# Layer 0's attention of a four-layer transformer: its side chain, its projections and the next group's stream at other places

### Which function is being tuned?

```python
q, k, v = jnp.einsum('bsx,xMnd->Mbnsd', x, qkv)           # 16 heads of 64
a = jnp.einsum('bnsd,bntd->bnst', q, k) * q.shape[-1] ** (-0.5)
cum = jnp.cumsum(rpe_bias[:, :s], axis=-1)
rel = jnp.arange(s)[:, None] - jnp.arange(s)[None, :]
bias = jnp.where(rel >= 0, cum[:, jnp.clip(rel, 0)], PAD) # causal
a = jax.nn.softmax(a + bias, axis=-1)
mix = jnp.einsum('bnst,bntd->bnsd', a, v)
return jnp.einsum('bnsd,ndx->bsx', mix, out_w)
...
x = _layernorm(x + _L0_attn_ref(x, ...))
gates = jax.nn.softmax(xt @ wg, axis=-1)                  # routing of the feed-forward block
expert_idx = jnp.argmax(gates, axis=-1)
locations = jnp.cumsum(mask1, axis=0) - 1.0               # place in the expert's queue
slot = expert_idx.astype(jnp.int32) * C + jnp.clip(pos, 0, C - 1)
```

### Which lines change?

Four things change in layer 0's groups. The statistics and the inverse root of the side chain stand ahead of VectorE's first eviction (`side.vector(dve, -1)`) where they stood in steps 0 and 1; the later links of the side chain move up by one or two steps, and two of them, which read PSUM after TensorE has made the logits and the counts, stand at the end of a step (`late`). The projections are given out as 2 ahead, then 4, 4, 4, 2, 2, 1, 1, 1, 1, 1, 1. The next group's stream is copied to `x_tok` by GpSimd in step 5, transposed to bank 7 in step 13 and evicted by ScalarE to `xT` in step 14; the residual is read from `x_all`, and `take_x` stands only ahead of the first group. The last group stands behind the loop, which covers groups 1 to 6.

```diff
--- before.py
+++ after.py
@@ -411,10 +411,10 @@
-        Side = namedtuple("Side", "tensor vector scalar gpsimd before_values before_out step6 step7")
+        Side = namedtuple("Side", "tensor vector late scalar gpsimd before_values before_out step6 step7")
         def attention(tag, keys_of, v_col, causal, wo, row_scale=None, bias=None, items=(), lead=0, during=(), rope=None,
-                      q_by=None, k_by=None, v_by=None, side=None):
+                      q_by=None, k_by=None, v_by=None, side=None, residual=None):
@@ -631,12 +631,14 @@
                         dve.wait_ge(made, t + 1)
                         dve.tensor_tensor(r_tok[:, t, :], bank[(7, 0, 1, 2)[t]][:, 0:P], base[:, t, :], ALU.add)
-                    base = x_tok[:, :, :]
+                    base = x_tok[:, :, :] if residual is None else residual
                     if bias is not None:
                         dve.tensor_tensor(acc[:, :, :], x_tok[:, :, :],
                                           bias.unsqueeze(1).broadcast_to([P, NT, P]), ALU.add).then_inc(biased, 1)
                         dve.wait_ge(biased, 1)
                         base = acc[:, :, :]
+                    if side is not None:
+                        side.vector(dve, -1)
                     for n in range(lead):
                         if not on_act(n):
                             take_item(n)
@@ -657,6 +659,8 @@
                             copy_out(i - 3)
                         for n in todo:
                             take_item(n)
+                        if side is not None:
+                            side.late(dve, i)
                         if i >= n_it + 2 and i - n_it - 2 < SC:
                             add_out(i - n_it - 2)
                     for t in range(SC, NT):
@@ -1126,9 +1130,12 @@
                     pool.wait_ge(ready, 1)
                     fetch(pool)
-        def norm_and_route0(group):
-
-
+        def l0_side(behind, ahead):
+
+
+
+            group = behind
+            norm = behind is not None
             n = NT * NE
             (lg, mx, ex, sm, eq, rk, best, hot, use, loc, pos, base, over, g_, wr) = [tiny[:, k, :] for k in range(15)]
             t3 = lambda ap: v3(ap, NT)
@@ -1138,113 +1145,137 @@
                 return col(ap).unsqueeze(2).broadcast_to([P, NT, NE])
             stat_done, mean_done, norm_step, x_done = bsem("s0_stat"), bsem("s0_mean"), bsem("s0_norm"), bsem("s0_x")
             turned, xt_done, kept = bsem("s0_turned"), bsem("s0_xt"), bsem("s0_kept")
-            logits, shifted, exped, picked, counted = (bsem("s0_logits"), bsem("s0_shifted"), bsem("s0_exped"),
-                                                       bsem("s0_picked"), bsem("s0_counted"))
-            placed, step_s = bsem("s0_placed"), bsem("s0_step")
+            logits, shifted, exped, picked, counted, fetched_counts = (bsem("s0_logits"), bsem("s0_shifted"), bsem("s0_exped"),
+                                                                       bsem("s0_picked"), bsem("s0_counted"), bsem("s0_fetched"))
+            placed, step_s, x_next_in, next_turned, next_xt = (bsem("s0_placed"), bsem("s0_step"), bsem("s0_next"), bsem("s0_nturned"),
+                                                               bsem("s0_nxt"))
             upto, ones = W("const", "upto"), W("const", "ones")
-            counts = {}
+            chains = {}
             def before_values(pe, j):
-                if j == 0:
-                    pe.wait_ge(xt_done, 1)
+                if norm and j == 0:
+                    pe.wait_ge(shifted, 1)
+                if norm and j == 3:
+                    pe.wait_ge(fetched_counts, 1)
             def before_out(pe):
-                pass
+                if ahead is not None:
+                    pe.wait_ge(next_xt, 1)
             def tensor(pe, i):
-                if i == 3:
+                if norm and i == 1:
                     pe.wait_ge(x_done, NT)
                     for t in range(NT):
                         last = nc.tensor.transpose(bank[6][:, t * P:(t + 1) * P], to_put[:, t, :], ident)
                     last.then_inc(turned, 1)
-                if i == 4:
-                    for t in range(NT):
-                        last = nc.tensor.matmul(bank[6][:, 256 + t * NE:256 + (t + 1) * NE], xT2[:, t * P:(t + 1) * P],
+                if norm and i == 2:
+                    pe.wait_ge(xt_done, 1)
+                    for t in range(NT):
+                        last = nc.tensor.matmul(bank[6][:, t * NE:(t + 1) * NE], xT2[:, t * P:(t + 1) * P],
                                                 W("first", "wg"), start=True, stop=True)
                     last.then_inc(logits, 1)
-                if i == 7:
+                if norm and i == 6:
                     pe.wait_ge(picked, 1)
                     nc.tensor.matmul(bank[6][:, 256:256 + n], upto, hot, start=True, stop=False)
                     for u in range(1, NT):
                         nc.tensor.matmul(bank[6][:, 256 + u * NE:256 + n], ones, hot[:, 0:n - u * NE], start=False, stop=u == NT - 1)
                     nc.tensor.matmul(bank[6][:, 320:320 + n], ones, hot, start=True, stop=True).then_inc(counted, 1)
+                if ahead is not None and i == 13:
+                    pe.wait_ge(x_next_in, 1)
+                    for t in range(NT):
+                        last = nc.tensor.transpose(bank[7][:, t * P:(t + 1) * P], x_tok[:, t, :], ident)
+                    last.then_inc(next_turned, 1)
             def vector(dve, i):
-                if i == 0:
-                    counts["norm"], counts["step"] = Chain(dve, norm_step), Chain(dve, step_s)
+                if not norm:
+                    return
+                if i == -1:
+                    norm_chain, chains["step"] = Chain(dve, norm_step), Chain(dve, step_s)
                     for t in range(NT):
                         dve.bn_stats(stats[:, t, :], r_tok[:, t, :]).then_inc(stat_done, 1)
                     for t in range(NT):
                         dve.wait_ge(stat_done, t + 1)
                         dve.bn_aggr(mv[:, t, :], stats[:, t, :]).then_inc(mean_done, 1)
-                norm, step = counts["norm"], counts["step"]
-                if i == 1:
                     dve.wait_ge(mean_done, NT)
-                    norm(dve.tensor_scalar(var_e[:, 0:NT], mv[:, 0:NT, 1], LN_EPS, None, ALU.add))
-                    rsqrt(dve, norm, var_e[:, 0:NT], rstd[:, 0:NT], newton[:, 0:NT])
-                if i == 2:
+                    norm_chain(dve.tensor_scalar(var_e[:, 0:NT], mv[:, 0:NT, 1], LN_EPS, None, ALU.add))
+                    rsqrt(dve, norm_chain, var_e[:, 0:NT], rstd[:, 0:NT], newton[:, 0:NT])
+                step = chains["step"]
+                if i == 0:
                     dve.wait_ge(put, 16 * NT * (group + 1))
                     for t in range(NT):
                         dve.tensor_scalar(to_put[:, t, :], r_tok[:, t, :], mv[:, t, 0:1], rstd[:, t:t + 1],
                                           ALU.subtract, ALU.mult).then_inc(x_done, 1)
                 if i == 4:
-                    dve.wait_ge(logits, 1)
-                    lgp = t3(bank[6][:, 256:256 + n])
-                    step(dve.tensor_reduce(col(mx), lgp, op=ALU.max, axis=AX))
-                    dve.tensor_tensor(t3(lg), lgp, spread(mx), ALU.subtract).then_inc(shifted, 1)
-                if i == 5:
                     dve.wait_ge(exped, 1)
                     step(dve.tensor_reduce(col(sm), t3(ex), op=ALU.add, axis=AX))
                     step(dve.tensor_reduce(col(best), t3(ex), op=ALU.max, axis=AX))
                     step(dve.reciprocal(col(g_), col(sm)))
                     step(dve.tensor_tensor(gate0[:, bass.ts(group, NT)], col(g_), col(best), ALU.mult))
                     step(dve.tensor_tensor(t3(eq), t3(ex), spread(best), ALU.is_equal))
-                if i == 6:
+                if i == 5:
                     step(dve.tensor_tensor(t3(rk), t3(eq), W("const", "desc8").unsqueeze(1).broadcast_to([P, NT, NE]), ALU.mult))
                     step(dve.tensor_reduce(col(use), t3(rk), op=ALU.max, axis=AX))
                     dve.tensor_tensor(t3(hot), t3(rk), spread(use), ALU.is_equal).then_inc(picked, 1)
+                if i == 6:
+                    dve.wait_ge(counted, 1)
                 if i == 7:
+                    step(dve.tensor_tensor(taken[:, :], taken[:, :], eq[:, 0:NE], ALU.add))
+                    step(dve.tensor_tensor(loc, loc, hot, ALU.mult))
+                    step(dve.tensor_reduce(col(pos), t3(loc), op=ALU.add, axis=AX))
+                    step(dve.tensor_tensor(t3(base), t3(hot), W("const", "slot0").unsqueeze(1).broadcast_to([P, NT, NE]), ALU.mult))
+                if i == 8:
+                    step(dve.tensor_reduce(col(use), t3(base), op=ALU.add, axis=AX))
+                    step(dve.tensor_scalar(col(over), col(pos), float(CAP), None, ALU.is_gt))
```

(83 more changed lines are left out.)

### What does the profiler show before the change?

One profiled execution on the slowest core, in us unless ns is written; L12 is line 12 of the kernel. 1 busy time (PEld: TensorE's weight loads), 2 busy tenths in 40 slices (PEclk: granted clock), 3 DMA queues, 4 the chain that ended last, 5 costly groups with the idle time before them and its releaser, 6 DMA issues. The chain is left out here.

```text
span 4365.3 us, 67132 instructions
## 1 busy us (share of the span) xinstructions
PE 3201.5 (73%) x22126; PEld 2039.6 (47%) x22126; DVE 2678.4 (61%) x8367; ACT 1890.4 (43%) x5232; POOL 1028.6 (24%) x1265
## 2 busy tenths in 40 slices
PE   5888888567888888876686766777767667667656
PEld 3554555334555555553443444434445445445444
DVE  4756666136666665664566555656666767767666
ACT  1644554124445444443233332333356555645635
POOL 1433443034334443320000000000022112213203
PEclk9999999779999999997787787878889788888878
DMA  2000000210000000000000000000000000000000
GB/s 93 3 4 3 3 5 3 101 49 4 3 4 4 2 4 4 4 1 37 1 0 0 0 0 0 0 0 0 1 4 1 4 4 1 4 4 1 4 4 4
DMA packets 21407, 39.96 MB, mean 9 GB/s; under 512 B 2172, under 2 KB 16541, under 8 KB 19928
## 3 DMA queue, kind: packets, MB, share of 16 engines
q1 hardware_dynamic: 18792, 31.82, 2.1%
q0 software_dynamic: 2304, 4.37, 0.4%
HBM read 27.86 MB, written 8.68 MB: 8 GB/s over the span
## 5 line engine op out<-in xcount | busy, mean ns | idle before, releaser
L682 POOL TENSOR_TENSOR prob<-prob,rsum 128x512 f32<-128x512 f32 x512 | 521.8, 1040 | 828.4 <-DVE rsum L617 827.3
L530 PE MATMUL banks<-probT,bigC 128*64 128x256 f32 (+1 forms) x3072 | 396.2, 378 | 150.5 <-DVE probT L628 80.4
L492 PE MATMUL banks<-bigB,bigA 64*128 64x256 f32 (+1 forms) x3072 | 416.7, 393 | 78.5 <-ACT prob L718 32.4
L604 DVE TENSOR_REDUCE nmax<-banks 128x4 f32<-128x1024 f32 x256 | 313.3, 1224 | 126.2 <-PE banks L492 125.9
L530 PEld LDWEIGHTS banks<-probT,bigC 128*64 128x64 f32 x3072 | 199.2, 138 | 335.2 <-ACT probT L739 194.3
L492 PEld LDWEIGHTS banks<-bigB,bigA 64*128 64x128 f32 x3072 | 258.2, 196 | 203.7 <-issue 65.6
L718 ACT ACTIVATE prob<-banks,nmax,tiny 128x256 f32<-128x256 f32 x512 | 284.2, 565 | 70.2 <-DVE nmax L611 66.1
L739 ACT ACTIVATE probT<-banks 128x512 f32<-128x512 f32 (+1 forms) x384 | 213.8, 557 | 186.7 <-PE banks L509 186.4
L718 ACT ACTIVATE prob<-banks,nmax 128x256 f32<-128x256 f32 x512 | 237.9, 477 | 123.7 <-DVE nmax L604 123.6
L628 DVE COPY probT<-banks 128x512 f32<-128x512 f32 (+1 forms) x384 | 246.7, 642 | 48.5 <-PE banks L509 42.5
L509 PEld LDWEIGHTS banks<-w_const,prob 64*128 64x128 f32 x5632 | 212.3, 142 | 116.8 <-issue 95.6
(11 more groups left out here) (465 smaller groups left out, 6642.4 us busy)
## 6 DMA issues: line engine op xcount, KB each, us to landing
home_l<-in_l1f SPq DMA_DIRECT2D x1, 2321.5 KB, 12.8
bigA<-in_l0f SPq DMA_DIRECT2D x4, 578.0 KB, 4.0
bigB<-in_l0f SPq DMA_DIRECT2D x4, 578.0 KB, 5.7
home_l<-in_l2f SPq DMA_DIRECT2D x1, 2312.0 KB, 9.9
home_l0a<-in_l3a SPq DMA_DIRECT2D x1, 2120.0 KB, 10.2
home_l0a<-in_l0a SPq DMA_DIRECT2D x1, 2048.0 KB, 10.2
slots<-prob SPq DMA_DIRECT2D x2, 1024.0 KB, 6.9
bigC<-rpe_rows SPq DMA_DIRECT2D x1, 2048.0 KB, 7.7
```

Of the source, the lines that this page charges most:

```text
L492: mm = nc.tensor.matmul(bank[2 * (i % 2) + e][:, qc * S:qc * S + keys[qc]], bigA[half(e), c, b * S + qc * P:b * S + qc * P + P], keys_of(c ...
L530: mm = nc.tensor.matmul(bank[6][half(e), q0:S], bigC[:, b * SC + kc, v_col(2 * c + e):v_col(2 * c + e) + HD], probT[:, i % 2, e, kc * S:kc ...
L604: reduced = dve.tensor_reduce(nmax[:, i, :, :], banks[:, 2 * (i % 2):2 * (i % 2) + 2, :] .rearrange("p e (q t) -> p e q t", q=SC), op=ALU. ...
L682: pool.tensor_tensor(v, v, rsum[:, i, e, :].unsqueeze(2).broadcast_to([P, SC, S]), ALU.mult)\
```

### How fast was the old version?

| | before |
|---|---|
| median of 3 runs | 4382.55 us (4374.87 to 4385.07) |
| profiled execution | 4367.12 us, span 4365.3 us |
| TensorE matmul / weight load busy | 73% / 47% |
| VectorE, ScalarE, GpSimd busy | 61%, 43%, 24% |
| mean granted TensorE clock | 0.865 |
| eight groups of layer 0's attention | about 72 to 750 us of the span |
| 155.50 to 236.50 us (second group, first pass of the loop) | 81.00 us, TensorE busy 69.22, VectorE 55.64, granted clock 1.00 |
| 236.50 to 325.00 us (third group, behind a loop edge, and its tail) | 88.50 us, TensorE busy 73.78, VectorE 55.76, granted clock 0.92 |
| 238.00 to 254.00 us (start of the third group) | granted clock 0.57 |

### Faster or slower?

The kernel now needs 0.68% less time.

| | before | after |
|---|---|---|
| median | 4382.9 us (4374.87 to 4385.07, 4 runs) | 4351.59 us (4348.18 to 4354.4, 4 runs) |
| ratio of times | | 0.9932, 95% interval 0.9914 to 0.9949 |
| profiled execution | 4367.12 us | 4353.78 us |
| granted clock, whole span | 0.865 | 0.863 |

The change made the kernel 0.7% faster, 31 us by the medians. Where time went is therefore told by the traces, and that part of the 31 us which they do not hold is left open.

A forecast was written before the change was run, and what follows sets the result against it. Layer 0's groups were taken as bound in turn by the group boundary, TensorE and VectorE. Gains of 16, 7, 10 and 5 us sum to 38 us off 4382.55, predicting 4345 us, range 4322 to 4369.

The forecast's parts named there:

- The boundary between groups: Layer 0's group starts: stream copy, transposes and eviction move into the previous group; net 2.3 us, seven times: 16 us gained.
- The chain ahead of the first key: Layer 0's group starts: about 4.1 us of statistics and inverse root against 3.8 us of slow projections; 0.3 us given back.
- The side chain taken out of step 1: Layer 0: TensorE's 1.29 us wait for a key goes; counted as 1 us gained, seven times: 7 us.
- The spread projections: Layer 0: three projections per group move from steps 5 to 7 to 8 to 10; 1.4 us, seven times: 10 us gained.
- The feared fullness of VectorE: Rival in layer 0's later steps: VectorE holds them, eight lengthen by 0.5 us each; 4390 us; 0.05 for slower.
- The last group out of the loop: End of layer 0's loop: one edge with its slow clock goes, an estimated 5 us gained.

### Why the time came out inside the forecast, and which steps failed

**What the runs add up to.** The whole kernel went from 4382.9 to 4351.6 us (ratio 0.9932, 0.9914 to 0.9949). Layer 0's attention went from 676.8 to 670.9 us in the traces, and the runs split this into three: taking the next group's stream inside the attention block and the last group out of the loop, without the rest, brought it to 635.2 us (-41.6 us); spreading the projections over eleven steps as well brought it to 627.0 us (-8.2 us); beginning the side chain ahead of the first projections, and moving its links, brought it back to 670.9 us (+43.9 us). Outside layer 0, layer 1 became 9.8 us shorter, the stretch between the layers 2.6 us longer, and the rest 0.7 us shorter in all. The main cause of the smallness of the gain is the side chain's new place: with it alone undone the kernel took 4308.0 us (ratio 0.9842, 0.9825 to 0.9858). In the traces the largest single part of what was gained net is the placement of layer 1's instructions, 9.8 of 13.8 us. The time landed in the forecast range since large errors cancelled.

**The boundary between groups, forecast at 2.3 us per group: mis-sized.** The forecast kept the 3.93 us of VectorE's idle time at a loop edge, and TensorE's slow clock behind it, as fixed costs of the edge. With the stream part alone VectorE was as late as before (4.00 us idle ahead of the first key), but TensorE does not share that lateness: it began its projections 1.7 us after the group's last product and worked while VectorE was still away. Its idle time at the edge fell from 6.9 us, with the stream's transposes inside it, to two waits of 1.72 and 1.48 us, and the clock that had fallen to 0.57 of full over the next 16 us stayed at 1.00: four records of the first projections took 1.98 us, not 3.75. From the first projection of a group to that of the next the loop then took 80.2 us in place of 87.3 us (401.2 and 436.4 us for five groups), a gain of about 7 us per group where 2.6 were counted for the stream. In layer 0 the slow clock came and went with TensorE's idle time at the edge, and most of that idle time hung on VectorE's copy. A short wait alone did not always keep the clock: at the edges of layer 1's loop ten records took 7.61 us behind a wait of 2.10 us in one kernel and 4.56 us behind 2.35 us in another.

**The chain ahead of the first key, forecast at 0.3 us per group: the step that failed.** The forecast set 4.1 us of chain against 3.8 us of projections at the slow clock and let both begin together. They do not. TensorE begins at 237.55 and has made the key by about 239.5; VectorE begins at 240.11, stops a second time for 1.78 us, and evicts the key at 244.96. So chain, late start and second gap lie in a row on the path: TensorE waits 6.17 us, and its clock falls after it (0.79 granted from 238 to 254 us, against 1.00 with the chain where it was). From the first projection to the first pair's reciprocals (of the sums of its softmax) it takes about 17.0 us, with the chain put back about 10.0 us; five groups behind loop edges took 434.2 us against 396.1 us. At the two places with no edge ahead of them (the second and the last group) both gaps of VectorE are missing, and the same stretch costs only 1 us more than with the chain put back (10.4 and 10.2 us against 9.3 and 9.4). Summed over the second to eighth groups, these starts make 37.0 of the 43.9 us. Evicting the first key ahead of the chain, with all else as changed, brought layer 0 to 657.5 us: 13.4 of the 43.9 us.

**The side chain taken out of step 1, forecast at -1 us per group: the direction was right, the total not.** The wait of 1.29 us for a key in step 1 did go, and from the first to the last reciprocals a group in the loop took 52.8 to 53.8 us with the new chain against 54.5 us with the old (both with spread projections), 8.6 us less over the seven groups. That cannot pay for 7 us at each group's start.

**The groups' ends, which the forecast left out: +14.0 us.** From a group's last reciprocals to the next group's first projection (for the last group, to the statistics behind it) it took 14.7 to 14.9 us with the chain put back and 15.9 to 18.5 us with it in its new place. The seven ends add up to 14.0 of the 43.9 us (the first group, which has no side chain, adds 1.5). The forecast counted only links of the chain that move up, but the stores of the routed tokens begin one step later than before. The last of them takes GpSimd from 308.37 to 309.38 in the third group, and TensorE then waits 0.92 us for GpSimd's normalisation ahead of the transposes at 311.36; with the chain put back the last store stood one step earlier, and TensorE did not wait for GpSimd there. In the fourth, sixth and eighth group TensorE also ran slow behind that wait (0.82 granted from 737 to 752 us). No run moved the stores alone, so this cause is read from the traces and not shown by an experiment.

**The spread projections, forecast at -10 us: about right.** By the traces they saved 8.2 us beside the old side chain and 13.5 us beside the new one (6.4 us by the medians). TensorE's busy time in a late stretch of 22 us rose from 16.28 to 18.57 us, and VectorE's, at 20.11 us before, was 17.35 us. The feared fullness of VectorE there did not eat the gain.

**The last group out of the loop, forecast at -5 us: mis-sized.** Its start cost 10.8 us before, from projection to first reciprocals, and 9.4 us with the stream part alone, while its neighbours inside the loop then took 9.8 to 10.2 us. Once the stream is inside, an edge costs under 1 us, so there was no 5 us left to save.

**Layer 1, not in the forecast: -9.8 us.** No work in it was changed. TensorE's wait ahead of the first projection at its loop's edges was 5.4 to 5.8 us, four times, before; after the change the first was 6.35 us and the other three 2.2 to 2.4 us. The cause is where the loop's instructions lie. With 216 idle instructions put ahead of layer 1 in the kernel before, which puts the loop at the same place modulo 256 as in the changed kernel, all four waits were 2.10 us and layer 1 took 1089.2 us in place of 1101.2; with 129 of them in the changed kernel the waits were 5.5 to 5.9 us again and layer 1 took 1102.4 us in place of 1091.4. The instruction packets of one queue, 16.4 KB each, followed each time: from the first loop edge on layer 1 had 35 before and none with the first shift, 7 after and 35 with the second. Over the whole kernel that queue went from 149 to 50 and from 63 to 154, but most of this is layer 3's loop, where 62 packets fewer left the time as it was (1252.3 us with and without them) and 61 more went with 7.0 us more. The Trainium skill (Runtime: NRT & Kernel Launch, Instruction fetch mechanics) says that instructions are fetched in blocks of 16 KiB, which are 256 instructions, that TensorE's instruction memory holds 2048 of them, and that a taken branch to a page outside the current window of two has to fetch it first. By the built program's list the loop has 1,747 TensorE instructions; in blocks of 256, counted from the first instruction of that list (what the launch puts ahead of it is not known), it spans eight in the two kernels with long waits and seven in the other two. The packets of 16.4 KB agree with blocks of 16 KiB, and that the loop over seven blocks needs no packet and the loop over eight needs 8 or 9 a pass agrees with a memory of about that size. The packets do not agree with a window of two: the loop that spans seven blocks went back to its start with no packet at all. Why the first edge of the loop kept a long wait in two of the kernels with a good placement (6.35 and 6.24 us, with packets in that pass) and not in the others (2.1 to 2.3 us) is open. TensorE's list alone cannot be the reason: with the first key evicted ahead of the chain, which changes VectorE's list alone, that wait was 2.23 us.

**What stays open.** The medians moved by 31 us and the traces by 13.8 us. The kernel before scatters by 22 us over its 26 later runs (4364.7 to 4386.4 us), that with the stream part alone by 5 us over four; one reason is seen, since two traces of one and the same layer 0 took 676.8 and 680.3 us by how many group starts fell into the slow clock, but no trace of the kernel before at its median was had. VectorE's late start (3.7 to 4.1 us at every edge of layer 0's loop, with and without the change, and at no other place of layer 0; 4.3 to 5.3 us at the loop edges of layers 2 and 3) and its second gap look like the same kind of instruction fetch. From 236 to 244 us, around the edge ahead of the third group, another instruction queue has three packets in the kernel before and in the changed one, and one packet in the same length of time around the start of the second group, where there is no edge. The same section of the Trainium skill (Runtime: NRT & Kernel Launch, Instruction fetch mechanics) gives most engines 512 instructions and not 2048. No run shifted VectorE's list alone, so for VectorE this is argued and not shown.

### What carries over to other kernels?

Ahead of the first thing that TensorE waits for behind a loop edge, put nothing on an engine that comes late over that edge: a chain that filled gaps in step 0 and 1 cost 7 us per group when it stood ahead of the first eviction. Look at each engine's own first start behind the edge in the trace before counting two of them as parallel. Do not take a slow clock for a fixed cost of the edge: look at the idle time ahead of it first, since in layer 0 the one went away with the other. Check the end of a pipeline as well as its start when work moves by a step. When untouched code changes its time, compare the waits named "issue" at its loop edges and the instruction packets of that loop, not of the whole kernel, and shift the code once by a known number of instructions before crediting the edit.

### What did the hardware show that was not expected?

- The engines do not come over a loop edge together: TensorE began 1.7 to 1.8 us after its last product, VectorE 3.7 to 4.0 us after its last addition, at all five edges of layer 0's loop, in the changed kernel.
- One unchanged TensorE loop took 11 to 12 us more or less over four edges by its place in the instruction list (1101.2 to 1089.2 us, 1091.4 to 1102.4 us). Behind a short wait the pass had no instruction packet of TensorE's queue, behind a long one 7 to 9 of them.
- An instruction that only waits on a full semaphore is not free: 216 of them on TensorE lengthened the stretch between the layers by 16.2 us (175.5 to 191.7 us), 129 of them by 5.5 us (178.1 to 183.6 us), 75 and 43 ns each. What the shift itself does to the loop in that stretch is not told apart.
